# Query and key stacks of a decoder layer: DRAM layout equal to the SBUF layout, output channels regrouped by head pair

**Profile.** How to read it: one execution, slowest core, us unless ns; L and a number is a source line. 1 busy time by engine, 2 the same in 40 slices (tenths; PEclk the granted TensorE clock), 3 DMA queues, 4 the chain that set the end, 5 groups by cost and what they waited for, 6 DMA issues and landing times. The chain is left out here.

```text
span 1258.5 us, 26901 instructions
## 1 busy us (share of the span) xinstructions
PE 1038.6 (83%) x9614; PEld 667.2 (53%) x9615; DVE 788.0 (63%) x1891; ACT 494.1 (39%) x896; POOL 413.6 (33%) x520
## 2 busy tenths in 40 slices
PE   1467788878898888988889888888874889999995
PEld 1234455545555555555555555555452667777773
DVE  3643758656585865858657586675564985555552
ACT  3224263434526445253452634526321653223321
POOL 3100244242433424334243442434443233223221
PEclk9577899979999999999999999999887999999997
DMA  5121221343121131221213112120153722121110
GB/s 170 36 69 39 57 45 55 74 164 77 40 82 47 54 73 52 73 47 54 76 42 82 46 54 66 54 69 8 45 150 113 250 60 59 55 60 55 55 51 1
DMA packets 131279, 86.77 MB, mean 69 GB/s; under 512 B 43438, under 2 KB 118847, under 8 KB 131168
## 3 DMA queue, kind: packets, MB, share of 16 engines
q1 hardware_dynamic: 124912, 70.40, 20.0%
q0 software_dynamic: 6256, 14.86, 3.9%
HBM read 58.35 MB, written 27.51 MB: 68 GB/s over the span
## 5 line engine op out<-in xcount | busy, mean ns | idle before, releaser
L1017 ACT ACTIVATE ALL<-BANKS 128x512 f16<-128x512 f32 (+5 forms) x263 | 129.6, 506 | 259.7 <-PE BANKS L610 108.9
L1623 POOL TENSOR_TENSOR ALL<-ALL 128x2 f32<-128x2 f32 x48 | 34.6, 720 | 384.8 <-DVE ALL L1251 384.8
L1322 DVE TENSOR_REDUCE ALL<-BANKS 128x4 f32<-128x1024 f32 x128 | 151.4, 1218 | 12.1 <-PE BANKS L687 12.1
L839 PE MATMUL BANKS<-ALL 128*128 128x256 f16 (+1 forms) x1152 | 151.4, 279 | 6.4 <-DVE ALL L1439 2.7
L963 PE MATMUL BANKS<-ALL 128*128 x936 | 147.4, 314 | 1.3 <-DVE ALL L1561 1.3
L619 PE MATMUL BANKS<-ALL 128*128 128x256 f16 (+1 forms) x768 | 88.3, 269 | 59.7 <-DVE ALL L1268 23.9
L1068 ACT ACTIVATE ALL<-BANKS 128x1024 f32<-128x1024 f32 x128 | 129.3, 1028 | 20.2 <-PE BANKS L705 20.2
L839 PEld LDWEIGHTS BANKS<-ALL 128*128 128x128 f16 (+1 forms) x1152 | 106.5, 101 | 44.0 <-issue 17.3
L963 PEld LDWEIGHTS BANKS<-ALL 128*128 128x128 f16 x936 | 92.0, 98 | 47.0 <-issue 1.7
L619 PEld LDWEIGHTS BANKS<-ALL 128*128 128x128 f16 x768 | 63.2, 103 | 89.7 <-DVE ALL L1268 29.1
L1709 POOL DMA_INDIRECT out<-ALL x39 | 42.4, 1088 | 191.0 <-DVE ALL L1546 172.8
(11 more groups left out here) (175 smaller groups left out, 1813.6 us busy)
## 6 DMA issues: line engine op xcount, KB each, us to landing
ALL<-qk_parts SPq DMA_DIRECT2D x192, 64.0 KB, 2.2
ALL<-in_w SPq DMA_DIRECT2D x16, 704.0 KB, 6.8
qk_parts<-ALL SPq DMA_DIRECT2D x64, 128.0 KB
token_rows<-ALL SPq DMA_DIRECT2D x16, 512.0 KB, 2.8
ALL<-q_parts SPq DMA_DIRECT2D x96, 64.0 KB, 2.4
ALL<-in_w SPq DMA_DIRECT2D x8, 640.0 KB, 8.6
ALL<-in_x SPq DMA_DIRECT2D x16, 256.0 KB, 3.0
q_parts<-ALL SPq DMA_DIRECT2D x32, 128.0 KB, 1.9
```

Source lines behind the costliest of these rows:

```text
L839: last = mm(BANKS[0:r, 6 + k, n * S:n * S + S], (S1, S3)[n][w][:, c, f * P:f * P + r], xTp[xp][:, c, :], start=(m == c == 0), stop=(m == 2 ...
L1017: act.activation(dst, src, ACT.Copy, scale=scale).then_inc(sem_, 1)
L1322: v.tensor_reduce(m1.rearrange("p t (k g) -> p k t g", k=2)[:, :, :, g], score_banks(g).rearrange("p k (t s) -> p k t s", t=TT), AX.X, ALU ...
```

**Old kernel.**

| what | value |
|---|---|
| time, median of 3 runs | 1257.57 us (1255.01 to 1258.78) |
| the profiled execution: its own time | 1260.32 us |
| its span | 1258.5 us |
| TensorE (PE) busy | 1038.6 us, 83% of the span |
| VectorE (DVE) / ScalarE (ACT) / GpSimd (POOL) busy | 788.0 / 494.1 / 413.6 us |
| mean granted TensorE clock | 0.943 |
| SyncE's DMA queue | 124912 packets, 70.40 MB |
| self stack: reads (64.0 KB each) / writes (128.0 KB each) | 192 / 64; 2.2 us from issue of a read to landing |
| cross query stack: reads (64.0 KB each) / writes (128.0 KB each) | 96 / 32; 2.4 us from issue of a read to landing |
| cross key stack: reads (19.2 KB each) / writes (38.5 KB each) | 96 / 32; 1.9 us from issue of a read to landing |

**Task.**

```python
x = x + attn(layernorm(x), w_Q, w_K, w_V)             # 16 heads of 16, softmax(q k / 4) v
x = x + xattn(layernorm(x), ctx, ctx, mask, Wq, bq, Wk, bk, Wv, bv, Wo, bo)   # ctx: 77 rows per batch
x = x + ffn(layernorm(x), router, w1, w3, w2, ws1, ws3, ws2)                  # 8 experts, 1 per token, and a shared one

# the heads, in both attentions
q = (x @ w_Q).reshape(Bs, Ts, H, HD).transpose(0, 2, 1, 3)
k = (x @ w_K).reshape(Bs, Ts, H, HD).transpose(0, 2, 1, 3)
scores = jnp.einsum('bhtd,bhsd->bhts', q, k) / jnp.sqrt(jnp.asarray(HD, x.dtype))
probs = jax.nn.softmax(scores, axis=-1)
```

**Patch.** The output channels of the weights of queries and keys are regrouped while the weights are split, so that partition (head of the pair, row, l) of a projection holds, for both column groups, what the stack needs side by side. The stacks in DRAM then have the layout of the SBUF stacks. A part is written once for each place that it has in a stack (three writes per stack, the high part twice), and a stack is read with two transfers, one per head of the pair, of 48 rows of 4 KB (self and cross queries and self keys) or 1,280 bytes (cross keys, now with their padding of 3 columns, which is zeroed once). Before, there were two writes and six reads per stack. The biases of the cross projections follow the new order and are loaded with two transfers each instead of one.

```diff
+        def by_head(w):
+            return w.rearrange("p c (l d m) -> p c l d m", l=H // 4, d=KD)
+        def by_pair(w):
+            return w.rearrange("p c (d m l) -> p c l d m", l=H // 4, d=KD)
...
-        qk_d = nc.dram_tensor("qk_parts", [4, D, S], F16, kind="Internal").ap()
-        q2_d = nc.dram_tensor("q2_parts", [2, D, S], F16, kind="Internal").ap()
-        k2_d = nc.dram_tensor("k2_parts", [2, D, SCP], F16, kind="Internal").ap()
+        q1_d, k1_d, q2_d = (nc.dram_tensor(f"{n}_stack", [2, KM, H // 2 * S], F16, kind="Internal").ap()
+                            for n in ("q1", "k1", "q2"))
+        k2_d = nc.dram_tensor("k2_stack", [2, KM, H // 2 * SCP], F16, kind="Internal").ap()
...
-        A_WR, A_RD, K_WR, K_RD, C_WR, C_RD = (16 * n for n in (4, 12, 2, 6, 2, 6))
+        A_WR, A_RD, K_WR, K_RD, C_WR, C_RD = (16 * n for n in (6, 4, 3, 2, 3, 2))
...
-            def put_parts(dram, n, part_, sem_, width=S):
-                sp.dma_start(dram[n].rearrange("(g p) t -> p g t", p=P)[:, :, 0:width],
-                             part_[:, :, 0:width]).then_inc(sem_, 16)
-            def stack(dst, dram, order, width, sem_):
+            def put_stack(dram, parts, sem_):
+                for n, p_ in enumerate(parts):
+                    sp.dma_start(dram[:, HD * n:HD * n + HD, :].rearrange("k r (l c) -> k (r l) c", l=H // 4),
+                                 p_.rearrange("p d t -> p (d t)")).then_inc(sem_, 16)
+            def get_stack(dst, dram, sem_):
                 for k in range(2):
-                    for n, o in enumerate(order):
-                        src = dram[o].rearrange("(g k r) t -> k r g t", k=2, r=HD)[k]
-                        sp.dma_start(dst[64 * k + HD * n:64 * k + HD * n + HD, :, 0:width],
-                                     src[:, :, 0:width]).then_inc(sem_, 16)
+                    sp.dma_start(dst[64 * k:64 * k + KM].rearrange("p g t -> p (g t)"), dram[k]).then_inc(sem_, 16)
...
             def stack_a(q):
                 plain_wait(sp, a_rd, q.n(A_RD, 0))
                 plain_wait(sp, a_free, A_FREE.after(q, "k"))
-                for n, p_ in enumerate((qh, ql, kh, kl)):
-                    put_parts(qk_d, n, p_, a_wr)
+                put_stack(q1_d, (qh, ql, qh), a_wr)
+                put_stack(k1_d, (kh, kh, kl), a_wr)
                 plain_wait(sp, a_wr, q.n(A_WR, A_WR))
-                stack(Q1[:, q.par], qk_d, (0, 1, 0), S, a_rd)
-                stack(K1[:, q.par], qk_d, (2, 2, 3), S, a_rd)
+                get_stack(Q1[:, q.par], q1_d, a_rd)
+                get_stack(K1[:, q.par], k1_d, a_rd)
...                                                    # stack_k2 and stack_q2 likewise
             def self_weights():
-                for n, ((hi, _), src) in enumerate(((Wq, Wq_in), (Wk, Wk_in), (Wv, Wv_in))):
+                for n, ((hi, _), src) in enumerate(((Wq, Wq_in), (Wk, Wk_in))):
                     act.wait_ge(loaded[n], 16)
-                    copy(flat(hi), src, self_hi)
+                    copy(by_pair(hi), by_head(split(src, KD)), self_hi)
+                act.wait_ge(loaded[2], 16)
+                copy(flat(Wv[0]), Wv_in, self_hi)
...                                                    # Xk and Xq, and the low parts on VectorE, likewise
+                for pad in (k2h, k2l):
+                    v.memset(pad[:, :, SC:SCP], 0.0)
...
-            act.wait_ge(loaded_bias, 64)
+            act.wait_ge(loaded_bias, 6 * 16)           # and so VectorE
...
             for dst, src in ((bq, xbq), (bk, xbk)):
-                g.dma_start(dst, src.rearrange("(k p) -> p k", p=P), allow_slow_non_contiguous=True).then_inc(loaded_bias, 16)
+                for d in range(KD):
+                    g.dma_start(dst[:, d:d + 1], src.rearrange("(l d m) -> d m l", l=H // 4, d=KD)[d],
+                                allow_slow_non_contiguous=True).then_inc(loaded_bias, 16)
```

More of the change, by code:

```diff
@@ L512, in stack_k2 @@
                 plain_wait(sp, a_free, A_FREE.after(q, "k2"))
-                for n, p_ in enumerate((k2h, k2l)):
-                    put_parts(k2_d, n, p_, k_wr, SC)
+                put_stack(k2_d, (k2h, k2h, k2l), k_wr)
                 plain_wait(sp, k_wr, q.n(K_WR, K_WR))
-                stack(K2[:, q.par], k2_d, (0, 0, 1), SC, k_rd)
+                get_stack(K2[:, q.par], k2_d, k_rd)
             def stack_q2(q):
@@ L520, in stack_q2 @@
                 plain_wait(sp, q2_split, q.n(1, 1))
-                put_parts(q2_d, 0, q2h, c_wr)
-                put_parts(q2_d, 1, q2l, c_wr)
+                put_stack(q2_d, (q2h, q2l, q2h), c_wr)
                 plain_wait(sp, c_wr, q.n(C_WR, C_WR))
-                stack(Q2, q2_d, (0, 1, 0), S, c_rd)
+                get_stack(Q2, q2_d, c_rd)
             def max_row(q, dst, src, sem_):
@@ L1121, in shared_weights @@
                 act.wait_ge(loaded_rest, 9 * 16)
-                for (hi, _), src in ((Xk, Xk_in), (Xv, Xv_in), (Xq, Xq_in), (Xo, Xo_in), (Wr, Wr_in)):
+                for (hi, _), src in ((Xk, Xk_in), (Xq, Xq_in)):
+                    act.activation(by_pair(hi), by_head(split(src, KD)), ACT.Copy)
+                for (hi, _), src in ((Xv, Xv_in), (Xo, Xo_in), (Wr, Wr_in)):
                     act.activation(flat(hi), src, ACT.Copy)
@@ L1228, in _ @@
             v.wait_ge(consts, CONSTS)
-            v.wait_ge(loaded_bias, 64)
+            v.wait_ge(loaded_bias, 6 * 16)
             def paddings():
@@ L1261, in self_weights @@
             def self_weights():
-                for n, ((hi, lo), src) in enumerate(((Wq, Wq_in), (Wk, Wk_in), (Wv, Wv_in))):
+                for n, ((hi, lo), src) in enumerate(((Wq, Wq_in), (Wk, Wk_in))):
                     v.wait_ge(self_hi, n + 1)
-                    v.tensor_tensor(flat(lo), src, flat(hi), ALU.subtract).then_inc(self_lo, 1)
+                    v.tensor_tensor(by_pair(lo), by_head(split(src, KD)), by_pair(hi), ALU.subtract).then_inc(self_lo, 1)
+                v.wait_ge(self_hi, 3)
+                v.tensor_tensor(flat(Wv[1]), Wv_in, flat(Wv[0]), ALU.subtract).then_inc(self_lo, 1)
             def a_xT_lo(q):
@@ L1411, in shared_weights @@
                 v.wait_ge(shared_hi, 1)
-                for (hi, lo), src in ((Xk, Xk_in), (Xv, Xv_in), (Xq, Xq_in), (Xo, Xo_in), (Wr, Wr_in), (S1, S1_in),
-                                      (S3, S3_in)):
+                for (hi, lo), src in ((Xk, Xk_in), (Xq, Xq_in)):
+                    v.tensor_tensor(by_pair(lo), by_head(split(src, KD)), by_pair(hi), ALU.subtract)
+                for (hi, lo), src in ((Xv, Xv_in), (Xo, Xo_in), (Wr, Wr_in), (S1, S1_in), (S3, S3_in)):
                     v.tensor_tensor(lo.rearrange("p k n -> p (k n)"), src, hi.rearrange("p k n -> p (k n)"),
```

**Outcome.** Change in run time: +20.7%.

| | before | after |
|---|---|---|
| time, median of 4 runs | 1258.17 us (1255.01 to 1258.78) | 1518.07 us (1513.06 to 1522.87) |
| ratio, 95% interval | | 1.2071 (1.2027 to 1.2116) |
| span of the profiled execution | 1258.5 us | 1517.0 us |
| TensorE busy | 1038.6 us, 83% | 1099.1 us, 72% |
| mean granted TensorE clock | 0.943 | 0.866 |

A forecast was written before the change was run, and what follows sets the result against it. The prediction held that stack trips matter only where TensorE waits: 12.2 us in the fill, 2.7 us for one cross query stack. Terms -2 - 0.3 + 1.5 + 0.5 = -0.3 us gave 1257.3 us, range 1251.5 to 1262.0.

The forecast's parts named there:

- the trips of the repeated iterations: Stacks' DRAM trips in repeated iterations: claimed hidden, last query read landing about 2 us after 470.1 us, cross product at 473.7 us.
- one write more: Drain: four reads less (3.36 us for six issues) against one added write, claimed to save 1.5 to 2.5 us net.
- The rival that was named: Steady iterations: queue-order waits booked under other engines, each of 16 giving back 0.4 us, for 1251 us; faster 0.28.
- bias transfers, two more: Start: two more GpSimd issues put off ACT's first copy, and the fill follows; up to 1.5 us slower.
- strided weight copies, once: Weight copies with strided writes, happening once: 0 to 1 us slower, entered in the sum as +0.5 us.
- first self stack: Fill: earlier stack meets the same busy VectorE, so little of the 12.2 us wait is gained; 0 to 0.5 us.
- cross query trip in the drain: Drain, where nothing covers the trip: fewer reads save 1.5 to 2.5 us of TensorE's 2.7 us wait.

**Why the prediction was wrong.**

The forecast was 1257.3 us, no change: fewer and longer reads would only shorten a trip through DRAM that the iterations hide anyway. Measured were 1518.07 us, 1.2071 times the time of before (1.2027 to 1.2116). The range ended at 1262 us.

**Main cause.** The changed write spans, in DRAM, two heads of a pair by 64 runs of 1 KB, and its packets keep only about 2 of 16 DMA engines busy: share 0.14 at 48 GB/s over 15 us, where the writes of before stood at 0.50 and 139 GB/s. Six writes then hold up the reads for 19.3 us (6.9 before, with four writes), three cross query writes for 10.4 us (2.4 before, with two), and TensorE waits for both in every batch, 237.8 us in all where it waited 14.9 us. With the same single write reordered (the head of the pair innermost) so that its outer dimension was 64, and as many bytes and transfers, the share was 0.72, the waits fell to 15.3 us and the kernel took 1288.5 us. With each write issued as two of 64 rows it took 1279.2 us. With the dimension of two left and the second copy of the high part left out, it was 1376.8 us, still at a share of 0.14; with the small outer dimension (three) moved from the writes to the reads, 1391.1 us, and the reads crept at 0.22.

The packets of SyncE's queue show the numbers of engines. The changed kernel moved 67952 of them. With the reordered write there were 2688 more (14 for each of the 192 writes), with each write issued as two 5760 more (30 for each), and with the small dimension moved to the reads 1024 more (14 for each of the 192 writes, less 13 for each of 128 reads).
**The step that failed first.** The forecast took the trips of the repeated iterations for hidden whatever the change did to them, and priced "one write more" as one more issue. The writes' shape was never looked at: the forecast counted transfers and took for granted that a 128 KB write lands as fast as one of before. Instead the writes of the self-attention stacks held up the reads for 19.3 us in place of 6.9, and TensorE waited in each of the 16 batches. The diff had the answer in `"k r (l c) -> k (r l) c"`: the old write, `"(g p) t -> p g t"`, has 128 outermost, the new one two. The rows read from the trace of before don't show this; it had to be read from the access pattern.

**The slack was real, but small.** That the trip was hidden in the iterations was right: the query reads landed near 472 us and the product came at 473.7 us. But some 2 us of slack were read as room enough for any outcome, when writes that take 8 us longer use them up in each batch. The rival that was named (a gain of 0.4 us per iteration) looked only at the faster side.

**The clock came on top.** After 7.9 us of idling TensorE's granted clock stood at 0.50 in the 2 us that followed, and over the whole kernel the same matmuls were busy for 60 us more. Of the 258.5 us between the spans, 60.5 us are this longer busy time and 198.0 us more idle time of TensorE. How long the kernel would take with the same waits at the full clock isn't shown; the runs that spread the writes bring back both.

**The terms of the sum, read mainly in the two runs with spread writes** (each write issued as two, or reordered with the head innermost).

| term | forecast | measured |
|---|---|---|
| bias transfers, two more | +1.5 us | +0.25 us in the changed kernel, +0.7 us with each write issued as two (first ScalarE copy at 8.41 and 8.87 us, 8.16 before) |
| strided weight copies, once | +0.5 us | +3.3 us on the path with each write issued as two (1.1 us VectorE's first low parts, 1.2 us ScalarE's later copies, 1.0 us VectorE's later low parts) |
| first self stack | -0.3 us | no gain: from the first write issue to the first product 11.0 us with the head innermost and 15.0 us with each write issued as two, 10.8 us before |
| cross query trip in the drain | -2 us | none: 7.1 us from the first write issue to the product before, 7.2 us with the head innermost, 9.3 us with each write issued as two |

The lines of ScalarE in the kernel after price the copies (busy us, mean ns of one, idle before): those of `Xk` and `Xq` with strided writes at L1127, then those that copy straight.

```profile
L1127 ACT ACTIVATE ALL<-ALL 128x512 f16<-128x512 f32 x2 | 2.5, 1363 | 0.0
...
L1130 ACT ACTIVATE ALL<-ALL 128x1408 f16<-128x1408 f32 x1 | 1.4, 1364 | 0.0
```

A copy of 512 elements whose fp16 results lie 8 bytes apart takes as long as a straight copy of 1408. VectorE's differences of source and high part, which give the low parts, lengthen too: 1.22 us for one with the regrouped order (two in 2.44 us), 0.63 us for one straight (three in 1.89 us before). In the runs with spread writes these lie on the path that sets the fill, because `max_pair` waits behind VectorE's weight splits; in the changed kernel it is the first stack that sets it, and VectorE idles 10.4 us for its product.

VectorE's part of it in the run with each write issued as two (start, duration):

```profile
36.83 2.43 DVE L1426 TENSOR_TENSOR ALL<-ALL 128x512 f16<-128x512 f32 x2 [6.77 <-ACT ALL L1134]
...
44.84 0.42 DVE L1433 TENSOR_TENSOR ALL<-ALL 64x256 f16<-64x256 f32 x1
45.74 5.75 DVE L1335 TENSOR_REDUCE ALL<-BANKS 128x4 f32<-128x1024 f32 x5 [0.48 <-PE BANKS L692]
```

The reduction starts 6.0 us later than before. Of these, 5.5 us are the later end of VectorE's work ahead of it (45.3 us, 39.8 before): 0.7 us the biases, 3.3 us the longer copies, 0.2 us small steps, and 1.3 us the second group of twelve projection products, which took 2.74 us in place of 1.48 us (why it did isn't shown). The last 0.5 us are a wait for the first stack's product. And the few long reads land no sooner: a read of 192 KB takes a median of 3.2 to 3.4 us from issue to landing for the query stacks in these runs, where reads of 64 KB took 2.2 to 2.4 us, so what SyncE saves in issues the reads and the third write give back. Of the 18 us by which the profiled span with each write issued as two exceeds that of before, 6.0 us are the fill, 9.6 us the batches between (811.2 against 801.6 us) and 2.4 us the rest. In the batches TensorE waited 4.6 us for the cross query stack, where it waited for none before, and was busy 3.9 us longer (680.2 against 676.3 us). With the head innermost the fill was 14.1 us longer, its weights being split by twice as many half copies and its biases loaded with eight transfers. In its batches (815.8 against 801.6 us) the waits for the stacks were those of before; TensorE was busy 8.8 us longer with as many matmuls, at a mean granted clock of 0.94 where it was 0.95, and waited 5.0 us more for ScalarE ahead of the cross-attention products. What brought these two about isn't shown.

**What to carry to other kernels.**

Price a transfer by its access pattern on both sides, not by bytes and rows: look at the outermost dimension of each first, and if it is 2 or 3, reorder or split the transfer so that a large one leads (64 and 128 were fast here). A share of the DMA engines that stands near 2/16 or 3/16 for microseconds while a consumer waits is the mark of it in a profile. A layout that makes rows longer has to be paid for where the data is regrouped, and a trip that is hidden by 2 us is one that a slower transfer exposes in every iteration.

**What the runs showed of the hardware that was not expected.**

- One 128 KB write with an outer dimension of two: share 0.14, 48 GB/s; the same bytes with 64 outer: 0.72, 127 GB/s; with 128 outer rows: 0.87, 179 GB/s. Reads with an outer dimension of three, small writes behind them: 0.22, 78 GB/s.
- A transfer adds one packet of 4 bytes per engine that carries it, to go by the counts: 2688 more for 192 writes that went from 2 engines to 16. So packet counts of a queue tell how many engines its transfers used.
- Issues behind such writes are held back: three issues of key writes took 9.07 us in SyncE's queue, where those of 128 outer rows took 1.43 us.
- ScalarE needs 1363 ns for 512 fp16 results that lie 8 bytes apart, against a mean of 618 ns for the three straight copies of the self-attention weights before. In the run with the head innermost, 256 results that lie 16 bytes apart took 1555 ns (mean of four). Whether the spacing or the order of the dimensions sets this isn't separated.
